# Attention: value products two steps behind the transposes, three transposed buffers, one result staging tile

**Trace summary.** How to read it: one execution, slowest core, us unless ns; L and a number is a source line. 1 busy time by engine, 2 the same in 40 slices (tenths; PEclk the granted TensorE clock), 3 DMA queues, 4 the chain that set the end, 5 groups by cost and what they waited for, 6 DMA issues and landing times.

```text
span 7565.3 us, 118513 instructions
## 1 busy us (share of the span) xinstructions
PE 7092.6 (94%) x37743; PEld 5853.3 (77%) x37744; DVE 3946.7 (52%) x7056; ACT 3416.2 (45%) x6382; POOL 1806.8 (24%) x1602
## 2 busy tenths in 40 slices
PE   7998998998997999992999999999999999999999
PEld 5777777777775877772888888888888888888887
DVE  5666666667665344436444444444444444444444
ACT  4666666666665122211443444444444443444443
POOL 1122122122110000001333333333333333333333
PEclk9999999999998999995999999999999999999999
DMA  2222222222222212221565555655555565566555
GB/s 73 55 66 59 54 65 62 52 66 62 55 51 84 98 62 67 76 76 43 150 184 164 161 152 156 177 162 166 160 159 166 161 163 161 161 164 173 156 159 150
DMA packets 313829, 875.34 MB, mean 116 GB/s; under 512 B 44128, under 2 KB 85600, under 8 KB 313568
## 3 DMA queue, kind: packets, MB, share of 16 engines
q0 software_dynamic: 98928, 365.58, 20.7%
q1 hardware_dynamic: 214640, 506.45, 20.6%
HBM read 614.84 MB, written 206.70 MB: 109 GB/s over the span
## 4 chain that ended last, share of the span: by engine, by line
PE 53%; DVE 0%; POOL 0%; issue 0%; DMA 0%; ACT 0%; DVEq 0%; POOLq 0%
PE ps_gu L1976 10%; PE ps_gu L1978 10%; PE ps_gu L1977 10%; PE ps_y L1976 5%; PE ps_y L1978 5%; PE ps_y L1977 5%; PE ps_xe L1996 3%; PE ps_xe L2005 1%; PE ps_l L1985 1%; PE ps_h L2088 0%; DVE logits L2250 0%; DMA x_rows<-rows,gather_s 0%; DVE xs_lo L2296 0%; DVE at_hi L2243 0%; POOL x_rows L1913 0%
## 5 line engine op out<-in xcount | busy, mean ns | idle before, releaser
L1976 PE MATMUL ps_gu<-xs_hi,gu_hi 128*128 128x512 f32 x3072 | 1213.8, 395 | 7.3 <-DVE gu_lo L2335 7.3
L1978 PE MATMUL ps_gu<-xs_hi,gu_lo 128*128 128x512 f32 x3072 | 1207.9, 393 | 0.0
L1977 PE MATMUL ps_gu<-xs_lo,gu_hi 128*128 128x512 f32 x3072 | 1205.2, 392 | 0.0
L1955 POOL TENSOR_TENSOR dn_lo<-raw_w,dn_hi 128x512 fp32r<-128x512 f32 x384 | 485.1, 1299 | 948.9 <-ACT dn_hi L2158 948.9
L1976 PEld LDWEIGHTS ps_gu<-xs_hi,gu_hi 128*128 128x128 f32 x3072 | 578.1, 188 | 130.5 <-DVE gu_lo L2335 7.7
L1977 PEld LDWEIGHTS ps_gu<-xs_lo,gu_hi 128*128 128x128 f32 x3072 | 578.4, 188 | 124.9
L1978 PEld LDWEIGHTS ps_gu<-xs_hi,gu_lo 128*128 128x128 f32 x3072 | 577.9, 188 | 124.8
L454 PE MATMUL ps_qkv<-xt_hi,w_hi 128*128 128x512 f32 x1512 | 619.5, 410 | 17.8 <-ACT proj L610 10.1
L1976 PE MATMUL ps_y<-dn_hi,hs_hi 128*128 128x512 f32 x1536 | 628.9, 409 | 0.0
L889 DVE TENSOR_TENSOR pt_lo<-ps_t,pt_hi 128x512 fp32r<-128x512 f32 (+3 forms) x768 | 425.2, 554 | 377.6 <-ACT pt_hi L710 373.1
L454 PE MATMUL ps_qkv<-xt_lo,w_hi 128*128 128x512 f32 x1512 | 609.1, 403 | 0.0
(11 more groups left out here) (331 smaller groups left out, 15535.7 us busy)
## 6 DMA issues: line engine op xcount, KB each, us to landing
raw_w<-w_gu SPq DMA_DIRECT2D x384, 512.0 KB, 4.1
raw_w<-w_down SPq DMA_DIRECT2D x192, 512.0 KB, 6.4
w_raw<-wqkv SPq DMA_DIRECT2D x192, 256.0 KB, 2.6
turned<-proj SPq DMA_DIRECT2D x512, 64.0 KB, 2.0
q_hi<-q_hi SPq DMA_DIRECT2D x128, 128.0 KB, 2.3
attn_out<-out_t POOLq DMA_DIRECT2D x128, 128.0 KB, 2.3
stage<-attn_out SPq DMA_DIRECT2D x32, 512.0 KB, 5.6
residual<-x SPq DMA_DIRECT2D x32, 512.0 KB, 4.5
```

The source lines that it names most:

```text
L1955: pool.tensor_tensor(dn_lo[:, f, a], raw_w[:, f, a], raw(dn_hi[:, f, a]), ALU.subtract).then_inc(dn_lo_ok, 1)
L1976: pe.matmul(out, a_hi, w_hi, start=first, stop=False)
L1977: pe.matmul(out, a_hi, w_lo, start=False, stop=False)
L1978: return pe.matmul(out, a_lo, w_hi, start=False, stop=last)
```

**Timings so far.**

- median of 3 runs: 7567.18 us
- the profiled execution's own time: 7565.3 us span, 118,513 instructions
- PE, weight load, DVE, ACT, POOL busy in the span: 94%, 77%, 52%, 45%, 24%
- PE busy, 300 to 1000 us: 640.17 of 700.00 us
- DVE and ACT busy, 300 to 1000 us: 474.62 and 466.86 us
- granted TensorE clock, 300 to 1000 us: 0.99

**Reference program.**

```python
x = layernorm(x, eps=1e-5)
q, k, v = (einsum("bsh,oh->bso", x, W).reshape(4, 1024, 16, 64).transpose(0, 2, 1, 3) for W in (Wq, Wk, Wv))
q, k = rope(q), rope(k)
scores = einsum("bhqd,bhkd->bhqk", q, k) / 8
attn = softmax(where(causal, -inf, scores))
out = einsum("bhqk,bhkd->bhqd", attn, v)
```

**Patch.** The value products of step `s - 2` now follow straight on the transposes of step `s`, ahead of the scores. `pt_hi` has three buffers in place of two; `pt_lo` keeps two, so VectorE waits until the product of `s - 2` has read its buffer. `lo_summand` and `add_parts` move from a unit's first step to its second; ScalarE's `normalise` comes behind `lo_summand`. `out_t` has one tile in place of two, and GpSimd's store is one step later. `SHARE` and the other tables stay.

```diff
-        pt_hi = m.sb("pt_hi", [P, 2, BANK], F32R)
+        pt_hi = m.sb("pt_hi", [P, 3, BANK], F32R)
-        out_t = m.sb("out_t", [P, 2, BANK])
+        out_t = m.sb("out_t", [P, BANK])
...
         # gpsimd: attention
-                    if s == 1 and not first:
+                    if s == 2 and not first:
                         store(b if p else b - 1, (p - 1) % NP, NU - 1)
                     for u in range(NU - 1):
-                        if s == steps_from(u + 1) + 1:
+                        if s == steps_from(u + 1) + 2:
                             store(b, p, u)
...
         # tensor: attention, behind the transposes of step s
                     mm.then_inc(tile_ok, 1)
+                    if s >= 2:
+                        weigh_values(j, slot, s - 2, base + tiles["probs", s - 2] + 1)
+                    elif not first:
+                        weigh_values(j - 1, 1 - slot, NS - 2 + s, base - 1 + s)
                     for ahead, unit, i in next_queries(s, last):
...
                         scores(j + ahead, (slot + ahead) % 2, unit, i)
-                    if 0 < s and not done:
-                        weigh_values(j, slot, s - 1, base + tiles["probs", s - 1] + 1)
-                    elif s == 0 and not first:
-                        weigh_values(j - 1, 1 - slot, NS - 1, base)
...
                             project(j + 1, p + 1, c, steps, ps_qkv)
-                    if done and 0 < s:
-
-                        weigh_values(j, slot, s - 1, base + tiles["probs", s - 1] + 1)
...
         # scalar: lo_summand
-                act.wait_ge(o_out[u % 2], LOADED + (j * 2 + u // 2) * 16)
-                act.activation(out_t[(1 - h) * HD:(2 - h) * HD, u % 2, :], ps_o[HD:P, :], ACT.Copy).then_inc(o_half, 1)
+                act.wait_ge(o_out, LOADED + (j * NU + u) * 16)
+                act.activation(out_t[(1 - h) * HD:(2 - h) * HD, :], ps_o[HD:P, :], ACT.Copy).then_inc(o_half, 1)
...
         # scalar: attention
-                    if s > 0:
-                        act.wait_ge(pv_ok, START + j * NS + s - 1)
-                    elif not first:
-                        act.wait_ge(pv_ok, START + j * NS - 1)
+                    if s >= 3 or not first:
+                        act.wait_ge(pv_ok, START + j * NS + s - 2)
                     off = P * max(0, kb - GQ * g)
-                    act.activation(pt_hi[:, s % 2, off:], ps_t[:, (1 + at) % 2, off:], ACT.Copy).then_inc(tile_hi_ok, 1)
+                    act.activation(pt_hi[:, s % 3, off:], ps_t[:, (1 + at) % 2, off:], ACT.Copy).then_inc(tile_hi_ok, 1)
+                    if kb == 1 and u > 0:
+                        lo_summand(j, u - 1)
+                    elif s == 1 and not first:
+                        lo_summand(j - 1, NU - 1)
                     for args in fresh:
                         normalise(*args)
                     fresh = []
-                    if kb == 0 and u > 0:
-                        lo_summand(j, u - 1)
-                    elif s == 0 and not first:
-                        lo_summand(j - 1, NU - 1)
...
         # vector: attention
                     dve.wait_ge(tile_hi_ok, START + (base + (at + 1)))
+                    if s >= 2 or not first:
+                        dve.wait_ge(pv_ok, START + j * NS + s - 1)
...
-                    if kb == 0 and u > 0:
+                    if kb == 1 and u > 0:
                         add_parts(j, u - 1)
-                    elif s == 0 and not first:
+                    elif s == 1 and not first:
                         add_parts(j - 1, NU - 1)
```

More of the change, by code:

```diff
@@ L241, in self_attention @@
         probs = [m.sb(f"probs{g}", [P, GQ, BANK * (g + 1)]) for g in range(S // BANK)]
-        first_load = m.sb("first_load", [2, 1])
+        first_load = m.sb("first_load", [1, 1])
         x_tile = probs[1]
-        pt_hi = m.sb("pt_hi", [P, 2, BANK], F32R)
+        pt_hi = m.sb("pt_hi", [P, 3, BANK], F32R)
         pt_lo = m.sb("pt_lo", [P, 2, BANK], F32R)
-        out_t = m.sb("out_t", [P, 2, BANK])
+        out_t = m.sb("out_t", [P, BANK])
         ps_s = m.ps("ps_s", [P, 2, 2 * BANK])
@@ L263, in self_attention @@
         inv_ok, norm_ok, norm_late, pv_ok = (m.sem(n) for n in ("inv_ok", "norm_ok", "norm_late", "pv_ok"))
-        o_half, o_ok, o_out = m.sem("o_half"), m.sem("o_ok"), [m.dma_sem(f"o_out{i}") for i in range(2)]
+        o_half, o_ok, o_out = m.sem("o_half"), m.sem("o_ok"), m.dma_sem("o_out")
         PAIRS = B * NP
@@ L374, in _ @@
         def _(pool):
-            for i in range(2):
-                pool.dma_start(first_load[i:i + 1, :], cos[0:1, 0:1]).then_inc(o_out[i], LOADED)
+            pool.dma_start(first_load[:, :], cos[0:1, 0:1]).then_inc(o_out, LOADED)
             def rest_of_w(j, i):
@@ L403, in store @@
                 pool.dma_start(attn_out[b, p, h * HD:(h + 1) * HD, g * BANK:(g + 1) * BANK],
-                               out_t[h * HD:(h + 1) * HD, u % 2, :]).then_inc(o_out[u % 2], 16)
+                               out_t[h * HD:(h + 1) * HD, :]).then_inc(o_out, 16)
             def prologue():
@@ L430, in _ @@
             for_pairs(pool, prologue, attention, drain)
-            for i in range(2):
-                pool.wait_ge(o_out[i], LOADED + 16 * PAIRS * NU // 2)
+            pool.wait_ge(o_out, LOADED + 16 * PAIRS * NU)
         @block.tensor
@@ L519, in weigh_values @@
                 both = v[slot][:, kb, h, :, :].rearrange("p a d -> p (a d)")
-                pe.matmul(ps_o[:, off:], both, pt_hi[:, s % 2, off:], start=(kb == 0), stop=False, skip_group_check=True)
+                pe.matmul(ps_o[:, off:], both, pt_hi[:, s % 3, off:], start=(kb == 0), stop=False, skip_group_check=True)
                 pe.matmul(ps_o[:, off:], both, pt_lo[:, s % 2, off:], start=False, stop=True,
@@ L528, in attention @@
                     h, g = UNITS[u]
-                    done = not last and ended(p, s)
                     if kb == 0:
@@ L576, in attention @@
                             project(j + 1, p + 1, c, steps, ps_qkv)
-                    if done and 0 < s:
-                        weigh_values(j, slot, s - 1, base + tiles["probs", s - 1] + 1)
             def drain():
-                weigh_values(PAIRS - 1, 1, NS - 1, first_tile(B - 1, NP - 1, False) + NS + 1)
+                for s in (NS - 2, NS - 1):
+                    weigh_values(PAIRS - 1, 1, s, first_tile(B - 1, NP - 1, False) + NS + 1)
             for_pairs(pe, prologue, attention, drain)
@@ L833, in add_parts @@
                 dve.wait_ge(o_half, START + j * NU + u + 1)
-                dve.tensor_tensor(out_t[h * HD:(h + 1) * HD, u % 2, :], ps_o[0:HD, :],
-                                  out_t[(1 - h) * HD:(2 - h) * HD, u % 2, :], ALU.add).then_inc(o_ok, 1)
+                dve.tensor_tensor(out_t[h * HD:(h + 1) * HD, :], ps_o[0:HD, :],
+                                  out_t[(1 - h) * HD:(2 - h) * HD, :], ALU.add).then_inc(o_ok, 1)
             def prologue():
@@ L887, in attention @@
                     dve.wait_ge(tile_hi_ok, START + (base + (at + 1)))
+                    if s >= 2 or not first:
+                        dve.wait_ge(pv_ok, START + j * NS + s - 1)
                     off = P * max(0, kb - GQ * g)
-                    dve.tensor_tensor(pt_lo[:, s % 2, off:], ps_t[:, (1 + at) % 2, off:], raw(pt_hi[:, s % 2, off:]),
+                    dve.tensor_tensor(pt_lo[:, s % 2, off:], ps_t[:, (1 + at) % 2, off:], raw(pt_hi[:, s % 3, off:]),
                                       ALU.subtract).then_inc(tile_lo_ok, 1)
```

**Effect.** Run time went up by 1.3%.

| | before | after |
|---|---|---|
| median | 7569.11 us (4 runs) | 7665.73 us (4 runs, 7662.32 to 7668.0) |
| ratio, 95% interval | | 1.0128 [1.0113, 1.0142] |
| profiled execution's span | 7565.3 us | 7662.2 us |
| last addition of the attention (`add_parts`) begins | 2357.7 us | 2455.6 us |

The change costs 97 us. All of it lies in the attention: its last addition begins 97.9 us later, and the spans differ by 96.9 us.

What follows compares the result with a forecast made beforehand. TensorE, busy nine tenths of the attention, was taken as the bound, so only its waits could be won: 68 less 30 less 20, about 18 us, cut to 10 faster for other queues, 7557 us, range 7528 to 7590.

Steps and rivals of the forecast that it cites:

- the products' wait for the low part: TensorE's value products waiting for the low part of their own tile: goes almost wholly, 68 us off.
- the transposes at a unit's start wait longer: TensorE at a unit's start, where scores now follow a product: about 0.3 us more twice a pair, 20 us back.
- the single staging tile costs nothing: One output tile in place of two: no cost, as its store has a whole unit to land.
- the wait for the emptied bank: TensorE's product waiting for the one result bank: 2 us a steady pair, 48 plus 6 less today's 24, 30 us back.
- The strongest other side: VectorE's rope work delays the addition in all units: 3.5 us a pair, 7585 us; slower by over 0.2% had 0.28.

**Why the prediction was wrong.**

**The main cause.** The kernel became 97 us slower, mostly since VectorE's addition, which empties the only result bank, moved from a unit's first step to its second and so came to stand behind the first rope multiplies of the next pair; these wait in VectorE's queue for a transfer. In the pair of heads read in the changed kernel the addition began 2.4 us after its half copy was done (0.3 us before), and TensorE stood idle 3.18 us at that place; over 12 steady pairs it was 2.81 us, against 0.30 before. (Of the eight pairs of a sequence the first six are steady pairs; the last two, the border pairs, have their projections and rope work at other steps.) With the rope multiplies alone put one step later the changed kernel took 7610.06 us: 55.7 of the 97 us came back. With the same order alone put into the kernel before, that kernel took 7660.95 us, 92 us more. So this order costs more than half of the loss. The 92 us show that it suffices for a loss of this size, but they are not its share in the changed kernel: TensorE's wait for the addition was longer there, 3.87 us a steady pair.

The Trainium skill, "PSUM — Partial Sum Buffer", section "Engine vs sequencer instructions", says that the queues of ScalarE and VectorE are strict first-in, first-out. By that rule a ready addition waits behind an unready multiply, and the trace agrees: operands ready at 1014.91 us, addition begun at 1017.29.

**What was right.** That the products' wait for the low part goes: 62.2 us fell to 0.5. That the transposes at a unit's start wait longer, 20 us: TensorE's waits at steps 4 and 16 grew from 1.61 to 2.18 us a steady pair, 0.57 x 24 = 14 us. That the single staging tile costs nothing: in the whole run ScalarE's half copy waited 1.2 us, all for products and nothing for a store.

**Where it failed: the wait for the emptied bank.** The prediction summed it as about 2 us a steady pair, 54 us in all with the border pairs. It came to 4.87 us a steady pair (2.81 at step 6, 1.26 at step 18, 0.80 at step 2), and 116.7 us in the trace from 300 us on. Three things were wrong in that term:

- Step 6. The prediction saw that the rope multiplies stand ahead, and gave them up to 0.9 us more. But VectorE first waits for the transfer (2.20 us in the pair read), then does 1.4 us of multiplies, a reciprocal and the subtraction. That wait was there to be read in the trace of the kernel before, 1.14 us of idle time of VectorE. It cost TensorE about 1 us a pair already, as the low part of that step stood behind it: 1.01 x 24 = 24 of the 62.2 us. The move put the addition behind it instead.
- Step 2. The unit that ends in the next pair was left out: 0.80 us, 24 times.
- The strongest other side was named rightly, VectorE's rope work delaying the addition, but it was given to all units, where the rope multiplies stand ahead of one addition of a steady pair's four; it was priced at 3.5 us a pair and 7585 us, and held for the less likely case.

**What was not in the sum at all.** The projections wait for ScalarE's copy of their bank, 35.3 us against 9.3. In the kernel before, the products of a step that ends a chain of projections stood behind that chain, where they could cover the copy; now they run earlier. That this is the reason is read from the diff, and no run undoes it alone. And the clock: behind the long wait TensorE was granted 0.50 (1.2 GHz) for about 5.5 us in the pair read. Such a stretch at 0.50 came at that place in 19 of the 24 steady pairs, and in none of them in the kernel before. Per steady pair the idle time of TensorE grew by 3.69 us (8.49 against 4.80), the pair by 5.09; the other 1.4 us are matmuls that take longer. So the steady pair adds up: 4.29 us more for the emptied bank, 1.11 for the projection bank, 0.57 for the transposes and 1.4 for slower matmuls, less 2.34 for the low part, make 5.03 us. With the rope multiplies put one step later, idle time and pair grew by nearly the same, 2.35 and 2.50 us, and the granted clock from 300 to 2250 us was 0.99 again, as before the change (0.97 with it). The Trainium skill, "TensorE: Matmul & The Clock Gate", section "HAM oscillation — how this bites in real kernels", tells of a kernel that falls to the lower clock again at every tile, as it waits for a transfer each time. The trace agrees in kind: here TensorE waited for an addition that stood behind a transfer, and the fall came in 19 of 24 steady pairs.

**Where the pairs differ.** Added up by the starts of the high copies, the 24 steady pairs took 1767.8 us after and 1659.1 before, 108.7 more, while the 7 border pairs that can be measured so took 523.0 after and 535.4 before, 12.4 less. In a border pair the first rope multiplies have their place in step 5, behind the addition, in both kernels. Shares and other places differ too in those pairs, and TensorE was at the lower clock for less of their time (24 us against 47), so this only agrees with the cause and is no proof.

**What stays open.** With the rope multiplies moved, 41 us of loss remain. The waits of that run say where they lie, per steady pair: 2.47 us more than before for the emptied bank, 1.52 for the copy of the projection bank and 0.56 for the transposes at a unit's start, less 2.34 for the low part, which is 2.21 of the 2.50 us by which the pair is longer. Swapping projections between a unit's first two steps brought 8 to 10 us. Emptying the bank first in its step took the wait for it from 76.6 to 24.2 us, and yet 7631.47 us, 21 more than with the rope edit alone, as the wait for the projection bank's copy rose from 44.4 to 82.6 us. Putting the scores ahead of the products again cost 28 us. So the rest seems to lie in how the queues of ScalarE and VectorE serve the emptying, the bank's copy and the low part by turns; no run parts these. The third buffer, the single staging tile and the products' place at the end of a chain of projections were not undone alone.

**What to carry to other kernels.**

When a step is moved in a software pipeline, list for every engine what will then stand ahead of it in that engine's queue, and what those pieces wait for. A wait of an engine that costs little today becomes the price of whatever is moved behind it: here VectorE's wait for a transfer, which had cost TensorE 1.01 us a steady pair by way of the low part, came to cost it 2.81 us by way of the addition, 24 times. Schedules tuned by a table (which step does the rope, which the projections) have to move together with the step that they were tuned around.

**What was unexpected of the hardware.**

A wait of about 3 us was dearer than its length. After 3.2 us idle TensorE was granted 0.50 for the next 5.5 us, where the kernel before, with waits of 0.32 and 0.84 us at that place, held 1.00 from 974 to 980 us. In the changed kernel this wait took 2.51 to 3.56 us in the 24 steady pairs, and the lower clock came with it in 19; with the rope multiplies one step later it took 0.85 to 1.04 us, and the lower clock came with it in none. In the kernel before with only the rope order changed, the wait for the addition was 3.87 us a steady pair in place of 0.30, and the 1.01 us wait for the low part behind it was gone; idle time grew by 2.62 us and the pair by 4.33, so 1.7 us a pair went to slower matmuls.
